# Expert biases of three rows as a product of gates and a bias table, with later casts, in an attention and mixture-of-experts kernel

**Trace summary.** One profiled execution on the slowest core, in us unless ns is written; L12 is line 12 of the kernel. 1 busy time (PEld: TensorE's weight loads), 2 busy tenths in 40 slices (PEclk: granted clock), 3 DMA queues, 4 the chain that ended last, 5 costly groups with the idle time before them and its releaser, 6 DMA issues.

```text
span 222.0 us, 6971 instructions
## 1 busy us (share of the span) xinstructions
PE 202.9 (91%) x2762; PEld 103.2 (46%) x2762; DVE 160.1 (72%) x478; ACT 123.1 (55%) x274; POOL 73.6 (33%) x114
## 2 busy tenths in 40 slices
PE   7989997898888979989999999999999979998995
PEld 2453443353244435653444466534445544545555
DVE  5557979876496689889766888887489844125885
ACT  3383003464563566476766856756687457864082
POOL 7389990102030220100555501035541100554322
PEclk9999998599796999999999999999999999999999
DMA  5255633363020022312140000000000000000001
GB/s 138 67 142 145 143 117 103 97 167 78 26 98 12 3 66 100 104 43 96 49 111 14 16 3 4 6 0 15 13 18 15 0 6 4 12 15 1 12 12 50
DMA packets 16848, 11.76 MB, mean 53 GB/s; under 512 B 4432, under 2 KB 16432, under 8 KB 16816
## 3 DMA queue, kind: packets, MB, share of 16 engines
q1 hardware_dynamic: 15072, 9.58, 15.4%
q0 software_dynamic: 768, 1.57, 2.6%
q10 hardware_dynamic: 976, 0.16, 0.4%
HBM read 1.73 MB, written 1.05 MB: 13 GB/s over the span
## 4 chain that ended last, share of the span: by engine, by line
PE 56%; DVE 22%; POOL 7%; ACT 6%; issue 5%; DMA 1%; SPq 1%; ACTq 0%; POOLq 0%; DVEq 0%
PE PV L771 10%; DVE MX L1182 9%; PE SM L700 5%; PE SA L852 4%; PE SA L749 4%; PE SA L644 3%; PE M L852 3%; PE SM L694 3%; DVE TOK L1162 3%; PE SA L743 3%; POOL RS L545 3%; PE M L665 2%; DVE ST L1144 2%; ACT FT L1022 2%; PE M L786 2%
## 5 line engine op out<-in xcount | busy, mean ns | idle before, releaser
L1182 DVE TENSOR_REDUCE MX<-SM 128x1 f32<-128x512 f32 (+5 forms) x192 | 98.4, 551 | 24.2 <-PE SM L700 23.4
L1001 ACT ACTIVATE PR<-SA 128x512 f32<-128x512 f32 x136 | 77.3, 600 | 51.0 <-PE SA L749 44.6
L700 PE MATMUL SM<-KS,QS 64*64 64x64 bf16 (+7 forms) x512 | 58.1, 292 | 0.0
L694 PE MATMUL SM<-MSK,identb 64*64 64x64 bf16 (+1 forms) x384 | 41.9, 218 | 7.2 <-DVE MX L1182 6.9
L749 PE MATMUL SA<-QS,KS 64*64 64x64 bf16 (+5 forms) x504 | 46.7, 286 | 0.0
L771 PE MATMUL PV<-PR,VB 128*32 128x256 f32 (+7 forms) x544 | 41.4, 417 | 0.0
L570 POOL TENSOR_TENSOR PROD<-PROD 128x512 f32<-128x512 f32 x11 | 14.0, 1275 | 53.4 <-ACT PROD L1038 52.7
L743 PE MATMUL SA<-MSK,identb 64*64 64x128 bf16 (+2 forms) x272 | 30.0, 228 | 1.0 <-DMA QS<-SH 0.9
L694 PEld LDWEIGHTS SM<-MSK,identb 64*64 64x64 bf16 x384 | 19.8, 106 | 21.5 <-DVE MX L1182 16.0
L743 PEld LDWEIGHTS SA<-MSK,identb 64*64 64x64 bf16 x272 | 13.8, 108 | 29.7 <-ACT PR L1001 16.7
L700 PEld LDWEIGHTS SM<-KS,QS 64*64 64x64 bf16 x512 | 25.1, 109 | 1.0
(11 more groups left out here) (168 smaller groups left out, 253.0 us busy)
## 6 DMA issues: line engine op xcount, KB each, us to landing
QS<-PT SPq DMA_DIRECT2D x48, 64.0 KB, 2.2
KS<-PT POOLq DMA_DIRECT2D x24, 64.0 KB, 2.3
KS<-PT SPq DMA_DIRECT2D x24, 64.0 KB, 2.1
X<-in_L_attn_x_dram SPq DMA_DIRECT2D x4, 256.0 KB, 3.5
QS<-ZR SPq DMA_DIRECT2D x8, 128.0 KB, 3.2
KS<-ON SPq DMA_DIRECT2D x8, 128.0 KB, 3.2
out_dram<-TOK SPq DMA_DIRECT2D x15, 64.0 KB, 1.5
WE<-in_L_ffn_We_dram SPq DMA_DIRECT2D x1, 512.0 KB, 5.3
```

What stands on the lines that cost most here:

```text
L694: pe.matmul(bank[SUB * s:SUB * s + SUB, 0:m * SUB * c].rearrange("p (j w) -> p j w", j=m)[:, :, SUB * i:SUB * c], identb[k, k], MSK[k, 0, ...
L700: last = pe.matmul(bank[SUB * s:SUB * s + SUB, SUB * c * j:SUB * c * (j + 1)], QS[k, b, h, SUB * i:SUB * c], KS[k, b, h, 0:SUB * c], start ...
L1001: act.activation(PR[:, turn_of % NPR, q:q + m, 0:w], att_bank(u, t)[:, :].rearrange("p (j w) -> p j w", j=m), ACT.Exp, scale=SCALE).then_i ...
L1182: dve.tensor_reduce(MX[:, u % 2, q:q + m, c - 1], SM[F % NSM][:, 0:m * SUB * c].rearrange("p (j w) -> p j w", j=m), AX.X, ALU.max).then_in ...
```

**Timings so far.**

- time, median of 3 runs: 223.68 us (220.93 to 223.9)
- profiled execution: time, span: 223.83 us, 222.0 us
- TensorE matmul busy: 202.9 us (91%)
- VectorE busy: 160.1 us (72%)
- ScalarE busy: 123.1 us (55%)
- GpSimd busy: 73.6 us (33%)
- mean granted TensorE clock: 0.969
- chain that ended last: TensorE 56%, VectorE 22%, GpSimd 7%, ScalarE 6%, issue 5%

**Computes.**

```python
def attention(x):                       # x: [4, 512, 128]
    c_q, c_kv = x @ W_dq, x @ W_dkv     # 128 -> 32
    Q, K, V = c_q @ W_uq, c_kv @ W_uk, c_kv @ W_uv
    attn = softmax(causal(Q @ K.T / sqrt(8)))
    return (attn @ V) @ W_o

def experts(x):
    gates = softmax(x @ Wg + bg)
    topk_gates, topk_idx = top_k(gates, 2)
    topk_gates /= topk_gates.sum(1)
    expert_out = einsum('nd,edo->neo', x, We) + be      # be: [8, 128]
    return sum(expert_out[topk_idx] * topk_gates)

x = x + attention(layernorm(x))
x = x + experts(layernorm(x))
```

**Modification.** For the first three rows the bias products before the expert products are gone. In their place the row's gates (128 tokens x 4 tiles x 8 experts) are transposed once to `GT` (32 x 128) and multiplied by `BQ` (32 x 512), a table with the fp32 biases in its four diagonal blocks; VectorE adds the result to the residual `X`, which the later sums read. `BQ` is zeroed by GpSimd and filled by four DMAs. The steps `gT` and `gB` are new users of the bank `M`, and the second tile's even expert product moves from step 34 to 35. The last row keeps its bias products; in the sum of its second tile by TensorE the residual is no longer a ninth term but is added by GpSimd to the first product. The preparation of the last row is one to three steps later, the subtraction for queries and keys one step later, the bf16 cast of the rest one more, and the first norm's statistics are spread over two steps.

```diff
@@ -45,14 +45,14 @@
 SHIFTING = 4
 LANDING = 2
 STACK1 = 26
-BIAS = 33
+BIAS = 30
 
 
 PREP = {2: dict(ln1=33, ln1_var=35, ln1_out=37, ln1_out2=38, xT=44, q=47, k=51, stack=54, stack2=73, v=92),
-        3: dict(ln1=57, ln1_var=59, ln1_out=61, ln1_out2=62, xT=65, q=68, k=72, stack=83, stack2=98, v=140)}
+        3: dict(ln1=57, ln1_var=59, ln1_out=62, ln1_out2=63, xT=67, q=70, k=73, stack=83, stack2=98, v=140)}
 
 POST = dict(oT0=9, oT1=12, onT=15, y=17, ln2=17, ln2_var=18, ln2_out=20, ln2_out2=21, x2T=24, logits=26, top=26,
-            index=27, index2=28, gates=29, gates2=30)
+            index=27, index2=28, gates=29, gates2=30, gT=32, gB=33)
 
 PADS = {2: 28, 3: 110}
 WEIGHTS = 34
@@ -60,11 +60,11 @@
 
 LAST_ROW = dict(oT0=209, onT=211, y=213)
 
-MOE = (30, 32, 34, 38, 40, 44, 48, 50)
+MOE = (30, 32, 35, 38, 40, 44, 48, 50)
 
 AT_END = ((2, 6), (2, 7))
 
-LATE = dict(xT=1, q=0, k=2, q_rest=0, k_rest=2, oT0=0, oT1=0, onT=0, y=0, x2T=0, logits=0, v=2, lo=1, hi=0, hi2=1)
+LATE = dict(xT=1, q=0, k=2, q_rest=1, k_rest=3, oT0=0, oT1=0, onT=0, y=0, x2T=0, logits=0, v=2, lo=1, hi=0, hi2=1, gB=1)
 
 MAX_FILLS = tuple((c, rows, j, 1) for c, first in ((8, 1), (7, 0), (6, 1), (5, 0))
                   for j in range(2) for rows in (first, 1 - first)) + tuple(
@@ -181,6 +181,8 @@
         OH = sb("OH", [P, B, 2, T, NE], F32)
         GW = sb("GW", [P, B, 2, T, NE], F32)
         G = sb("G", [P, B, T, NE], F32)
+        GT = sb("GT", [T * NE, P], F32)
+        BQ = sb("BQ", [T * NE, T, DO], F32)
         PROD = sb("PROD", [P, 2, NE, DO], F32)
 
 
@@ -246,6 +248,12 @@
         s_e1 = sem("top_exp")
         s_gate = sem("gate_steps")
         s_g = sem("gates_done")
+        s_gz = sem("bias_table_zeroed")
+        s_bq = sem("bias_table_in")
+        s_gtp = sem("gatesT_in_psum")
+        s_gt = sem("gatesT_copied")
+        s_gbp = sem("gated_biases_in_psum")
+        s_xb = sem("gated_biases_added")
         s_b = sem("bias_steps")
         s_bz = sem("bias_zero_rows_made")
         s_bin = sem("bias_rows_in")
@@ -257,6 +265,7 @@
         s_adp = [sem("second_tile_summed_in_psum"), sem("fourth_tile_half_summed_in_psum")]
         s_half = sem("fourth_tile_half_weighted")
         s_ad = sem("second_tile_copied")
+        s_px = sem("input_added_to_first_product")
         s_o = [sem("even_tile_out"), sem("odd_tile_out")]
         s_store = sem("stored")
 
@@ -301,7 +310,7 @@
             return [(r, k) for r in range(B - 1) for k in range(2 * T)
                     if MOE[k] + NF * (2 * r + 3) == now - late and (r, k) not in AT_END]
 
-        POST_STEPS = ("oT0", "oT1", "onT", "y", "x2T", "logits")
+        POST_STEPS = ("oT0", "oT1", "onT", "y", "x2T", "logits", "gT", "gB")
         M_ORDER = sorted([(PREP[r][step], step, r) for r in PREP for step in ("xT", "q", "k", "v")] +
                          [(POST[step] + NF * (2 * r + 3), step, r) for r in range(B - 1) for step in POST_STEPS] +
                          [(MOE[k] + NF * (2 * r + 3), "lo", T * r + k // 2) for r in range(B - 1) for k in range(0, 2 * T, 2)])
@@ -313,6 +322,7 @@
             sem, count = dict(xT=(s_xt, m + 1), q=(s_r[0], nth(m)), k=(s_r[1], nth(m)), v=(s_v, 2 * (m + 1)),
                               oT0=(s_on, T * m + 2), oT1=(s_on, T * (m + 1)), onT=(s_ont, T * (m + 1)),
                               y=(s_x1, T * (m + 1)), x2T=(s_x2t, T * (m + 1)), logits=(s_lg, T * (m + 1)),
+                              gT=(s_gt, m + 1), gB=(s_xb, m + 1),
                               lo=(s_me[0], m + 1))[before]
             pe.wait_ge(sem, count)
 
@@ -468,6 +478,9 @@
                 sp.dma_start(WG[:, :], Wg).then_inc(s_w, 16)
                 sp.dma_start(BG[:, :], bg.partition_broadcast(P)).then_inc(s_w, 16)
                 sp.dma_start(WE[:, :, :], We.rearrange("e d o -> d e o")).then_inc(s_w, 16)
+                sp.wait_ge(s_gz, 1)
+                for t in range(T):
+                    sp.dma_start(BQ[NE * t:NE * (t + 1), t, :], be).then_inc(s_bq, 16)
                 sp.wait_ge(s_bz, 1)
                 sp.wait_ge(s_b, 5)
                 for n in range(3):
@@ -573,7 +586,10 @@
                 pool.wait_ge(s_sum[o], 3 * v + 2)
                 pool.tensor_tensor(pr[:, 0, :], pr[:, 0, :], pr[:, 1, :], ALU.add).then_inc(s_sum[o], 1)
                 pool.wait_ge(s_sum[o], 3 * v + 3)
-                pool.wait_ge(s_x1, tiles(b, WHOLE[0]) if b < B - 1 else tiles(b, HALVES[t // 2]))
+                if b < B - 1:
+                    pool.wait_ge(s_xb, b + 1)
+                else:
+                    pool.wait_ge(s_x1, tiles(b, HALVES[t // 2]))
                 pool.tensor_tensor(TOK[:, b, t, :], pr[:, 0, :], X[:, b, t, :], ALU.add).then_inc(s_o[o], 1)
 
             def value_ones(par):
@@ -596,6 +612,7 @@
             for o in range(2):
                 split_second(o)
             pool.memset(BEP[:, :], 0.0).then_inc(s_bz, 1)
+            pool.memset(BQ[:, :, :], 0.0).then_inc(s_gz, 1)
             for now in range(NF * (NU + 1) + LAG):
                 if now == STACK1:
                     for g in range(2):
@@ -618,6 +635,9 @@
                         expert_sums(b, k // 2)
             rstd(1, B - 1, HALVES[1])
             pool.wait_ge(s_g, T * B)
+            pool.wait_ge(s_me[0], summed(B - 1, 1) + 1)
+            pool.tensor_tensor(products(B - 1, 1)[:, 0, :], products(B - 1, 1)[:, 0, :], X[:, B - 1, 1, :],
+                               ALU.add).then_inc(s_px, 1)
             expert_sums(B - 1, 0)
 
 
@@ -823,11 +843,23 @@
                                      start=True, stop=True)
                 last.then_inc(s_lgp, part[1])
 
+            def turn_gates(b):
+                pe.wait_ge(s_g, T * (b + 1))
+                m_free(pe, "gT", b)
+                pe.transpose(M[0:T * NE, 0:P], G[:, b, :, :].rearrange("p t e -> p (t e)"), ident[:, :]).then_inc(s_gtp, 1)
+
+            def gated_biases(b):
+                if b == 0:
+                    pe.wait_ge(s_bq, 16 * T)
+                m_free(pe, "gB", b)
+                pe.matmul(M[:, :], GT[:, :], BQ[:, :, :].rearrange("k t o -> k (t o)"),
+                          start=True, stop=True).then_inc(s_gbp, 1)
+
             def expert_biases(b, k):
 
                 t, half = k // 2, k % 2
                 n = T * b + t
-                if b == 0 and k == 0:
+                if b == B - 1 and k == 0:
                     pe.wait_ge(s_bin, 48)
                 if b < B - 1 and half == 0:
                     m_free(pe, "lo", n)
@@ -842,21 +874,23 @@
                     pe.wait_ge(s_ot, NU + 1)
                 if b == B - 1 and k >= 6:
                     pe.wait_ge(s_lg, tiles(b, HALVES[k - 6]))
-                cols = slice(4 * DO * half, 4 * DO * (half + 1))
-                pe.matmul(expert_bank(b, k)[:, :], ON[:, 0:P], BEP[:, cols], start=True, stop=False)
+                if b == B - 1:
+                    cols = slice(4 * DO * half, 4 * DO * (half + 1))
+                    pe.matmul(expert_bank(b, k)[:, :], ON[:, 0:P], BEP[:, cols], start=True, stop=False)
 
             def experts(b, k):
 
                 t, half = k // 2, k % 2
                 cols = slice(4 * DO * half, 4 * DO * (half + 1))
                 pe.matmul(expert_bank(b, k)[:, :], FT[:, b, t, :], WE[:, :, :].rearrange("p e n -> p (e n)")[:, cols],
-                          start=False, stop=True).then_inc(s_mep[half], 1)
+                          start=(b < B - 1), stop=True).then_inc(s_mep[half], 1)
 
             def add_products(n, bank, terms):
 
                 if n == 0:
                     pe.wait_ge(s_me[0], summed(B - 1, 1) + 1)
                     pe.wait_ge(s_me[1], summed(B - 1, 1) + 1)
+                    pe.wait_ge(s_px, 1)
                 else:
                     pe.wait_ge(s_half, 1)
                 for i, term in enumerate(terms):
@@ -900,6 +934,10 @@
                     for r, k in experts_due(now):
                         expert_biases(r, k)
                         experts(r, k)
+                    for r in due("gT", now):
+                        turn_gates(r)
+                    for r in due("gB", now):
+                        gated_biases(r)
                     for r in due("oT0", now):
                         oT(r, 0)
                     for r in due("oT1", now):
@@ -946,7 +984,7 @@
             for k in range(4, 2 * T):
                 expert_biases(b, k)
                 experts(b, k)
-            add_products(0, SM[2], [products(b, 1)[:, e, :] for e in range(NE)] + [X[:, b, 1, :]])
+            add_products(0, SM[2], [products(b, 1)[:, e, :] for e in range(NE)])
             add_products(1, SA[0], [half_products(e) for e in range(NE // 2)])
 
 
@@ -1021,6 +1059,10 @@
                 t = slice(part[0], part[0] + part[1])
                 act.copy(FT[:, b, t, :].rearrange("p t n -> p (t n)"),
                          post_bank(b, part)[:, P * t.start:P * t.stop]).then_inc(done, part[1])
+
+            def copy_gates(b):
+                act.wait_ge(s_gtp, b + 1)
```

(27 more changed lines are left out.)

**Predicted.** The prediction took TensorE as close to the only limit in the first three rows' expert stages: 223.7 - 2.6 + 1.0 - 1.0 = 221.1 us, 8 times in 10 between 217.8 and 224.3 us.

**Outcome.** The edit cost 3.8% of the run time.

The changed kernel takes 231.16 us (median of 4 runs, 230.41 to 231.95) against 222.97 us before: ratio 1.038, 95% interval 1.029 to 1.047. It is slower by 8.2 us. The profiled execution has a span of 228.3 us against 222.0, and the mean granted TensorE clock is 0.939 against 0.969.

The account below looks back on a forecast made before the run.

Parts of the forecast that it names:

- the charge for the ring: First three rows' stages: TensorE waits in the new shared-bank ring cost 1.0 us in all, mostly in the first row.
- case for the other side: Three stages: 2 us ring stalls each, later maxima, larger clock dips; about 226.5 us; slower by over 2% had chance 0.07.
- Removing the bias products: First three rows: 24 bias products leave TensorE's chain, saving 0.22 us each, 5.28 us in all.
- The ring's own work: Each of three rows adds one fp32 product, 0.86 us, and one transpose, about 0.12 us: 2.94 us on TensorE.
- The preparation's moves: Moved cast and later preparation of the last row free maxima that TensorE waits for: -1.0 us.
- The close: Closing chain: -0.44 us in the third row's last tile, 0.22 us less in the last row's sum, GpSimd's add hidden.

Follow-up runs that it names:

- the gated biases alone: Changed kernel with the casts, last row's preparation and statistics put back as before, keeping the transposed gates and one bias product per row: 234.97 us (one run).
- the moves alone: Kernel before with only the later casts, later preparation of the last row and split statistics, biases as before: 219.67 us, ratio 0.982.

**Why the prediction was wrong.**

**The main cause.** The prediction gave 221.1 us with a range of 217.8 to 224.3; the kernel took 231.16 us against 222.97 before. The slowdown is the ring through the one shared bank: first weighing, transpose of the gates, ScalarE's copy, gated product, VectorE's add, next expert product. It stops TensorE for 1.1 and 0.9 us in the first row and for 1.1 and 1.1 us in the second, and the granted clock is halved for 6 to 7 us behind it. With the gated biases alone the kernel took 234.97 us (one execution). The stretch from one row's attention to the next took 46.8 and 47.0 us with the ring, and 40.9 and 40.8 us with neither biases nor ring, so the ring costs 5.9 and 6.2 us. It adds up: 2.0 and 2.2 us of waits, 1.36 us of its own products, and the half clock, for which zero products in TensorE's waits brought back 2.3 and 2.7 us (stretches of 44.5 and 44.3 us at full clock, 224.55 us for the kernel): 5.7 and 6.3 us. Moved behind the second tile, with the same work, the ring left stretches of 42.8 and 42.6 us, and the kernel took 223.25 us. Of what the two stretches lost against the kernel before (5.4 and 5.7 us), a lead of 6.1 us from the other moves hid about half in the profiled span, and the part behind them added 1.3 us.

**The step that failed: the charge for the ring.** The prediction named the ring and its two waits, but took back 1.0 us for all rows together. Without its own products the ring cost 5.9 - 1.4 = 4.5 us in the first row and 6.2 - 1.4 = 4.8 us in the second. The prediction priced the waits as waits, and too short. They are 2.0 and 2.2 us (the kernel before waits there too, for the first weighing, but only 0.2 us in the first row), and the clock adds to them. In the stage from 98 to 112 us the clock was 0.76, which is 0.24 x 14 = 3.4 us at most; part of that lies in the waits, where TensorE has no work to be slowed, and filling the waits brought 2.3 and 2.7 us back. The prediction's case for the other side (stalls of 2 us in each of three stages, later maxima and larger clock dips around 55 to 85 us, 226.5 us) had the stalls of the first two rows right and the rest not: the clock over 50 to 85 us rose from 0.90 to 0.95, the waits for maxima there fell, and the new dips lie behind the ring's waits. In the third row, where VectorE has no maxima left to do, the ring doesn't stop TensorE: the clock is 0.99 in 190 to 205 us.

**Removing the bias products: mis-sized.** The prediction took 0.22 us for each, 1.76 us a row. Taking them out with nothing in their place gave 0.5 us in each stretch and a ratio of 0.995 (0.989 to 1.001) for the kernel. Inside the stages a bias and an expert product stood in the chain with 0.34 + 0.86 = 1.20 us, and with the bias product taken out the same expert product stood with 1.08 us; the six such pairs in the two rows give 0.12 us each. An expert product's two weight loads take 0.19 us each with no bias product ahead, and about as much shows there (1.08 - 0.86 = 0.22 us); with one ahead, the loads begin with the bias product, and the expert product adds 0.86 us only. The Trainium skill says in "TensorE: Matmul & The Clock Gate", section "Step-by-step: what each phase is for", that TensorE may load the next weights while the present product runs, where the row groups don't conflict or the load goes to the background weight buffer; the loads that begin at 108.86 us, with the bias product, and the 0.86 us behind it agree with the overlap. Of 8 x 0.12 = 1.0 us a row, the gain of the two products ahead of the first weighing went into the wait for it, where the next product started at 105.69 us in place of 105.60 us; where the rest of the missing half went isn't shown. Read from the chain that closes the kernel, 0.22 us is right for the third row's last tile (its products stand with 0.86 us and nothing ahead of them), but it was carried to stages where it doesn't hold.

**The ring's own work: mis-sized.** Priced at 0.86 + 0.12 us, it stands in the chain with 1.09 + 0.27 = 1.36 us a row. With that, 1.0 us less and 1.4 us more, there was no TensorE work to win in a stage even without a wait. That is a part of why the kernel with the ring behind the second tile is not faster than the one before, though its clock is full.

**The preparation's moves: right in mechanism and sign, too small.** The prediction had -1.0 us for maxima that come free earlier. Alone the moves gave 219.67 us against 222.46 us, ratio 0.982 (0.973 to 0.991), from a lead of 4.8 us when the first row's attention ends; in the whole change the lead was 6.1 us. TensorE's waits for maxima between 50 and 85 us fell from 5.0 us to 1.7 us with the moves alone and to 1.1 us in the whole change, and a clock of 1.00 and 0.95 in place of 0.90 gave more, which the prediction didn't count. The casts one step later have 3.8 us of the lead, but alone they gain nothing at the end (ratio 0.999, 0.994 to 1.004); in their profiled execution the lead went where the clock was 0.77 in 175 to 190 us and had been 1.00.

**The close: right.** The third row's last tile lost its two bias products of 0.22 us, the sum of the second tile went from 2.01 us for nine terms to 1.78 us for eight, and the add on GpSimd was hidden: the sum follows the last product without a wait. That the part behind the two expert stretches still took 57.0 us in place of 55.7 goes with the third row's ring, 1.36 us, and a clock of 0.61 in 186 to 190 us, 0.39 x 4 = 1.6 us, where the kernel before had 1.00. With 0.44 + 0.23 us saved in the close and 6 x 0.12 us at the other six products this adds up to 1.6 us, an estimate from these rows, beside 1.3 us measured.

```profile
222.11 0.86 PE SM L885 x2
222.97 1.78 PE SM L897 x16
```

**Not settled.** Why one idle stretch is answered by half clock and another like it isn't. In the third row TensorE waits 0.9 us for VectorE and 0.4 us for ScalarE in the kernel before and in the changed one alike, busy for 2.70 of 4 us in both, and over the next 4 us the clock is 1.00 in the one and 0.61 in the other. Nor is it shown how much of the ring's remaining 1.9 and 1.8 us, at full clock and behind the second tile, is its work and how much the second wait; 1.36 us of work and 0.3 us of wait are seen. Open, too, are the 57.9 us that this kernel took behind the two expert stretches, against 55.7 us before, and why all the moves of the preparation gain 1.8% while the casts, with most of the lead, alone gain nothing. A ring through a bank of its own was not tried, as all eight banks are in use.

**What to carry to other kernels.**

Count a new dependency through a shared bank by what the engine at its other end is doing at that moment: an engine that is behind with other work turns each hand-over into a stop. Where TensorE is the limit and near full clock, price a pair of stops of about 1 us by the half clock that may follow, too: here it cost 2.3 to 2.7 us a row, as much again as the stops. If a stop can't be avoided, move it (7.9 us back here) or fill it with products that are thrown away (6.6 us back). Before taking small products out, look at what they cover: a product ahead of one with a long weight load may cost less than it takes.

**What the runs showed of the hardware that was not expected.**

- Two waits of 1.1 and 0.9 us within 5 us in the first row, and of 1.1 and 1.1 us in the second, with TensorE busy in between, came with half clock for 6 to 7 us; with zero products in these waits the clock stayed full in both stages.
- The clock remained halved after 104 us although TensorE was busy for all of the next 4 us, and came back at about 108.4 us.
- Waits of 0.9 and 0.4 us in the third row were followed by a full clock in the kernel before and by one of 0.61 over 4 us in the changed one.
- A bf16 product of 512 columns ahead of an fp32 product of 512 columns cost 0.12 us of the chain and not the 0.22 us that it has where products follow each other without a break, as the fp32 product alone takes 1.06 to 1.08 us in place of 0.86 us.
